# Reordering the front of the first adjacency pass: turns between e's chunks, another load order, and unread products

## The diff under test

Four things change, all in the first pass. VectorE turns and places the first units between the chunks of e, and for the first three units ScalarE places 8, GpSimd 7 and VectorE 1 of the 16 blocks instead of 6, 6 and 4. TensorE waits for the chunks of e one by one, and runs 18 products of 128 x 256 whose result is not read at three places of the first panel. The second panel takes its products in another order, and the first y is copied at unit 3 and not at unit 4. The pieces of chunks 1 and 3 are loaded later than before, in every panel, and the made pieces of the first two panels and the second panel's rows sooner.

```diff
--- before.py
+++ after.py
@@ -77,7 +77,13 @@
 
 TAKEN = [("loaded", 0, 0), ("made", 0, 0), ("made", 0, 2), ("loaded", 1, 0), ("made", 1, 0),
          ("made", 1, 2), ("loaded", 2, 0), ("loaded", 3, 0), ("made", 2, 0), ("made", 2, 2)]
+
+TAKEN_SECOND = [("loaded", 0, 0), ("loaded", 1, 0), ("made", 0, 0), ("made", 0, 2), ("loaded", 2, 0),
+                ("loaded", 3, 0), ("made", 1, 0), ("made", 1, 2), ("made", 2, 0), ("made", 2, 2)]
 SECOND_AFTER = [0, 1, 1, 1, 1, 1, 1, 1, 1, 2]
+
+
+SPINS = {0: 6, 4: 9, 8: 3}
 
 
 PIECE_ORDER = [0, 2, 4, 1, 3]
@@ -89,6 +95,12 @@
 ACT_BLOCKS = [(q, r) for q, r in BLOCKS if q ^ r == 2] + [(0, 3), (3, 0)]
 POOL_BLOCKS = [(q, r) for q, r in BLOCKS if q ^ r == 1] + [(1, 2), (2, 1)]
 BLOCKS_BEFORE_Y = 3
+
+
+FIRST_UNITS = 3
+FIRST_DVE_BLOCKS = [(3, 3)]
+FIRST_ACT_BLOCKS = [(q, r) for q, r in BLOCKS if q ^ r >= 2]
+FIRST_POOL_BLOCKS = [(q, r) for q, r in BLOCKS if q ^ r < 2 and (q, r) != (3, 3)]
 
 
 EARLY = 3
@@ -331,23 +343,32 @@
 
             def round_of_loads(k, first=0, last=False):
                 for u in range(first, SLOTS):
-                    ahead = [] if last and u == SLOTS - 1 else PIECE_ORDER
+                    pieces = [(k, u, c) for c in PIECE_ORDER[MADES:]]
+                    if not last or u < SLOTS - 1:
+                        pieces += [(k + (u + 1) // SLOTS, (u + 1) % SLOTS, c) for c in MADE]
                     for m in range(LOADS):
                         load_rows(k, u, m)
-                        for c in ahead[m:m + 1] if m < LOADS - 1 else ahead[m:]:
-                            load_piece(k + (u + 1) // SLOTS, (u + 1) % SLOTS, c)
-
-
-            for c in PIECE_ORDER[:MADES]:
+                        for piece in pieces[m:m + 1] if m < LOADS - 1 else pieces[m:]:
+                            load_piece(*piece)
+
+
+            for c in MADE:
                 load_piece(0, 0, c)
-                load_rows(0, 0, PIECE_ORDER.index(c))
+            for m in range(LOADS):
+                load_rows(0, 0, m)
+            load_piece(0, 1, MADE[0])
+            load_rows(0, 1, 0)
+            for m, c in enumerate(MADE[1:], start=1):
+                load_piece(0, 1, c)
+                load_piece(0, 0, PIECE_ORDER[MADES + m - 1])
+                load_rows(0, 1, m)
             for m in range(MADES, LOADS):
-                load_rows(0, 0, m)
+                load_rows(0, 1, m)
             for c in PIECE_ORDER[MADES:]:
-                load_piece(0, 0, c)
-            for c in PIECE_ORDER:
                 load_piece(0, 1, c)
-            round_of_loads(0, first=1)
+            for c in MADE:
+                load_piece(0, 2, c)
+            round_of_loads(0, first=2)
             with sp.Fori(1, ROUNDS - 1) as k:
                 round_of_loads(k)
             round_of_loads(ROUNDS - 1, last=True)
@@ -405,11 +426,12 @@
             nc.gpsimd.tensor_tensor(stacked[:, 0:D - 1], stacked[:, 0:D - 1],
                                     stacked[:, D - 1:D].to_broadcast([P, D - 1]), ALU.subtract).then_inc(ident_ready, 1)
 
+            pool.wait_ge(ident_ready, 4)
             for n in range(PANELS * MADES):
                 pool.wait_ge(blocks_turned, n + 1)
                 if n >= MADE_BUFFERS:
                     pool.wait_ge(made_used, n + 1 - MADE_BUFFERS)
-                for q, r in POOL_BLOCKS:
+                for q, r in FIRST_POOL_BLOCKS if n < FIRST_UNITS else POOL_BLOCKS:
                     last = nc.gpsimd.tensor_copy(quadrant_column(made_unit(n), r, q),
                                                  quadrant_column(blocks_of(n), q, r))
                 last.then_inc(pool_placed, 1)
@@ -472,10 +494,14 @@
                     act.wait_ge(blocks_turned, made_count(k, u, v) + 1)
                     if not isinstance(k, int) or n >= MADE_BUFFERS:
                         act.wait_ge(made_used, made_count(k, u, v) + (1 - MADE_BUFFERS))
-                for q, r in ACT_BLOCKS[first:end]:
+                blocks = ACT_BLOCKS
+                if isinstance(k, int) and k == 0 and n < FIRST_UNITS:
+                    blocks = FIRST_ACT_BLOCKS
+                    end = len(blocks) if end == len(ACT_BLOCKS) else end
+                for q, r in blocks[first:end]:
                     last = nc.scalar.copy(quadrant_column(made_unit(n), r, q),
                                           quadrant_column(blocks_of(n), q, r))
-                if end == len(ACT_BLOCKS):
+                if end == len(blocks):
                     last.then_inc(act_placed, 1)
 
             def copy_yt(done, parity):
@@ -493,7 +519,13 @@
                     before = u > 0 or not isinstance(k, int) or k > 0
                     for v in range(MADES):
                         n = u * MADES + v
-                        if v == 1 and before:
+                        if v == 0 and isinstance(k, int) and u == 1:
+                            place(k, n, 0, 1)
+                            copy_yt(1, 0)
+                            place(k, n, 1, BLOCKS_BEFORE_Y)
+                            copy_y(1)
+                            place(k, n, BLOCKS_BEFORE_Y, len(ACT_BLOCKS))
+                        elif v == 1 and before and not (isinstance(k, int) and u == 1):
                             copy_yt(k * SLOTS + u, u + 1)
                             place(k, n, 0, BLOCKS_BEFORE_Y)
                             copy_y(k * SLOTS + u)
@@ -575,7 +607,8 @@
             dve.wait_ge(scale_step, 4)
             dve.wait_ge(x_loaded, 16)
 
-            for c in range(CHUNKS):
+            def make_e(c):
+
                 dve.wait_ge(xw_ready, c + 1)
                 nc.vector.tensor_tensor(
                     rows(chunk(e_ht, c)), rows(acc[:, c, :]),
@@ -584,7 +617,6 @@
                 dve.wait_ge(xw_scaled, c + 1)
                 nc.vector.tensor_tensor(chunk(e_ht, c), chunk(e_ht, c), chunk(x_front, c),
                                         ALU.add).then_inc(e_ready, 1)
-
 
             def turn_blocks(k, n):
 
@@ -604,20 +636,35 @@
                 dve.wait_ge(blocks_turned, made_count(k, 0, n) + 1)
                 if not isinstance(k, int) or k > 0 or n >= MADE_BUFFERS:
                     dve.wait_ge(made_used, made_count(k, 0, n) + (1 - MADE_BUFFERS))
-                for q, r in DVE_BLOCKS:
+                for q, r in FIRST_DVE_BLOCKS if isinstance(k, int) and k == 0 and n < FIRST_UNITS else DVE_BLOCKS:
                     last = nc.vector.tensor_copy(quadrant_column(made_unit(n), r, q),
                                                  quadrant_column(blocks_of(n), q, r))
                 last.then_inc(dve_placed, 1)
 
-            def round_of_made(k, last=False):
-                for n in range(SLOTS * MADES):
+            def round_of_made(k, first=0, turned=MADE_BUFFERS, last=False):
+                for n in range(first, SLOTS * MADES):
+                    for ahead in range(turned, MADE_BUFFERS):
+                        turn_blocks(k, n + ahead)
+                    turned = MADE_BUFFERS
                     place(k, n)
                     if not last or n + MADE_BUFFERS < SLOTS * MADES:
                         turn_blocks(k, n + MADE_BUFFERS)
 
-            for n in range(MADE_BUFFERS):
-                turn_blocks(0, n)
-            round_of_made(0)
+            turn_blocks(0, 0)
+            make_e(0)
+            make_e(1)
+            place(0, 0)
+            turn_blocks(0, 1)
+            make_e(2)
+            turn_blocks(0, 2)
+            place(0, 1)
+            make_e(3)
+            make_e(4)
+            place(0, 2)
+            turn_blocks(0, 3)
+            place(0, 3)
+            turn_blocks(0, 4)
+            round_of_made(0, first=MADES + 1, turned=1)
             with dve.Fori(1, ROUNDS - 1) as k:
                 round_of_made(k)
             round_of_made(ROUNDS - 1, last=True)
@@ -708,7 +755,6 @@
                 pe.wait_ge(xt_copied, c + 1)
                 times_blocks(acc[:, c, :], xt, c, w_ui if c < USER_CHUNKS else w_ii, xw_ready)
 
-            pe.wait_ge(e_ready, CHUNKS)
 
             def first_product(u, c, t, pair, start, stop):
 
@@ -720,9 +766,18 @@
                                          start=start and i == 0, stop=stop and i == 1)
                 return last
 
+
+            def spin(times):
+
+                for _ in range(times):
+                    pe.matmul(bank_y[:, 2 * P:4 * P], ident[:, :], columns_sb[:, 0:2 * P], start=True, stop=True)
+
             def first_of_pair(k, u, at):
-                kind, m, t = TAKEN[at]
+                kind, m, t = (TAKEN_SECOND if isinstance(k, int) and k == 0 and u == 1 else TAKEN)[at]
                 start, stop = at == 0, at == len(TAKEN) - 1
+                if isinstance(k, int) and k == 0 and u == 0:
+                    spin(SPINS.get(at, 0))
+                    pe.wait_ge(e_ready, (LOADED[m][0] if kind == "loaded" else MADE[m]) + 1)
                 if kind == "loaded":
                     pe.wait_ge(rows_landed[(u * LOADS + m) % BUFFERS], rows_landings(k, u, m))
```

## What the kernel has to compute

```python
u = par_u[0] * par_u[1] * (diag_u[:, None] * x[:2048] @ W_u) + x[:2048]
i = par_i[0] * par_i[1] * (diag_i[:, None] * x[2048:] @ W_i) + x[2048:]
e = concatenate([u, i])
h = adj @ (adj.T @ e)
x1 = layernorm(x + layernorm(h) * gamma + beta + x)
XB = x1 @ B.T
mlp = tanh(concatenate([x1, t]) @ W1 + b1) @ W2 + b2
out = layernorm(x1 + mlp + adj @ XB - sum(adj, 1) * XB)
```

## Baseline

| | before |
|---|---|
| time, median of 3 runs | 609.39 us (608.22 to 609.86) |
| profiled execution | 608.93 us, its span 607.0 us |
| PE busy | 573.1 us (94%) |
| DVE, ACT, POOL busy | 359.8, 264.9, 274.8 us |
| DMA | 235.39 MB, mean 388 GB/s |
| chain that ended last | PE 83%, DMA 14% |
| DVE turn of a unit (L600) | 60 of 2311 ns |
| ACT copy of a block (L476) | 360 of 616 ns |
| POOL copy of a block (L413) | 360 of 673 ns |
| DVE copy of a block (L608) | 240 of 670 ns |
| PE idle before L718 products | 10.8 us + 4.0 us |

### Its profile

The page is one execution under the profiler, slowest core; times in us unless marked ns, Lnnn a source line. Parts: engine busy times, 40 slices in busy tenths (PEclk is TensorE's granted clock), DMA queues, the critical chain, the costliest instruction groups (busy, mean ns, idle before and its releaser), DMA issues.

```text
span 607.0 us, 9928 instructions
## 1 busy us (share of the span) xinstructions
PE 573.1 (94%) x3480; PEld 261.0 (43%) x3480; DVE 359.8 (59%) x628; ACT 264.9 (44%) x459; POOL 274.8 (45%) x396
## 2 busy tenths in 40 slices
PE   5369999999999999999999999999999999999993
PEld 5234455554555554555545454333443233333331
DVE  2988878788787889887879874257650000000035
ACT  2565766566666666675656675121121300000011
POOL 0575766676766666676667677500006000000023
PEclk9689999999999999999999999999999999999997
DMA  8999999999999999999999973569999999999993
GB/s 307 423 418 417 417 417 419 416 418 415 417 418 419 418 418 419 418 419 417 419 417 416 412 276 118 207 247 422 421 421 423 421 420 421 421 421 423 420 421 116
DMA packets 39053, 235.39 MB, mean 388 GB/s; under 512 B 4336, under 2 KB 4720, under 8 KB 15728
## 3 DMA queue, kind: packets, MB, share of 16 engines
q1 hardware_dynamic: 39024, 235.02, 94.6%
HBM read 233.69 MB, written 1.31 MB: 387 GB/s over the span
## 4 chain that ended last, share of the span: by engine, by line
PE 83%; DMA 14%; DVE 2%; ACT 1%; issue 0%; DVEq 0%
PE acc L750 28%; PE acc L810 20%; PE bank_a L718 15%; PE bank_v L718 13%; DMA ring<-in_adj 9%; DMA scratch<-in_adj_rows 4%; PE bank_y L759 2%; PE bank_y L697 1%; DMA ring<-in_x 1%; PE bank_v L851 1%; PE acc L859 1%; PE acc L690 1%; DVE e_ht L585 1%; PE bank_v L690 1%; DVE e_ht L580 1%; ACT e_ht L532 0%
## 5 line engine op out<-in xcount | busy, mean ns | idle before, releaser
L413 POOL COPY scratch<-scratch 32x512 f32<-32x512 f32 x360 | 242.2, 673 | 132.0 <-DVE scratch L600 64.6
L476 ACT COPY scratch<-scratch 32x512 f32<-32x512 f32 x360 | 221.7, 616 | 54.1 <-PE bank_a L718 20.5
L750 PE MATMUL acc<-ring,y_sb 128*64 128x512 f32 x800 | 202.2, 594 | 0.4 <-ACT y_sb L489 0.4
L810 PE MATMUL acc<-ring,scratch 128*64 128x512 f32 x776 | 170.8, 594 | 1.8 <-DMA ring<-in_adj 1.2
L600 DVE STREAM_TRANSPOSE scratch<-ring 128x2048 f32<-128x2048 f32 x60 | 138.6, 2311 | 54.5 <-ACT scratch L476 49.6
L608 DVE COPY scratch<-scratch 32x512 f32<-32x512 f32 x240 | 160.8, 670 | 5.9 <-PE bank_a L718 3.2
L718 PE MATMUL bank_v<-scratch,e_ht 128*64 128x256 f32 x800 | 105.1, 388 | 10.8 <-DVE scratch L608 7.4
L718 PE MATMUL bank_a<-scratch,e_ht 128*64 128x256 f32 x800 | 105.6, 386 | 4.0 <-DMA scratch<-in_adj_rows 4.0
L810 PEld LDWEIGHTS acc<-ring,scratch 128*64 128x64 f32 x776 | 54.2, 137 | 111.4 <-issue 104.0
L718 PEld LDWEIGHTS bank_v<-scratch,e_ht 128*64 128x64 f32 x800 | 57.3, 140 | 75.6 <-issue 48.2
L718 PEld LDWEIGHTS bank_a<-scratch,e_ht 128*64 128x64 f32 x800 | 57.0, 139 | 71.6 <-issue 52.2
(11 more groups left out here) (66 smaller groups left out, 195.8 us busy)
## 6 DMA issues: line engine op xcount, KB each, us to landing
ring<-in_adj SPq DMA_DIRECT2D x177, 1024.0 KB, 13.3
scratch<-in_adj_rows SPq DMA_DIRECT2D x80, 512.0 KB, 9.4
scratch<-in_adj SPq DMA_DIRECT2D x3, 1024.0 KB, 4.8
ring<-in_x SPq DMA_DIRECT2D x1, 1280.0 KB, 5.5
out_rows<-scratch SPq DMA_DIRECT2D x5, 256.0 KB, 2.0
scratch<-in_x SPq DMA_DIRECT2D x1, 1024.0 KB, 4.9
scratch<-in_x SPq DMA_DIRECT2D x1, 256.0 KB, 2.6
columns_sb<-in_columns SPq DMA_DIRECT2D x1, 181.5 KB, 5.3
```

The lines of the kernel that those rows point to most:

```text
L413: last = nc.gpsimd.tensor_copy(quadrant_column(made_unit(n), r, q), quadrant_column(blocks_of(n), q, r))
L476: last = nc.scalar.copy(quadrant_column(made_unit(n), r, q), quadrant_column(blocks_of(n), q, r))
L750: last = pe.matmul(acc[h * D:(h + 1) * D, c, :], y_sb[:, f * D:(f + 1) * D], piece(u, c, f, h), start=first and f == 0, stop=False, skip_g ...
L810: last = pe.matmul(acc[h * D:(h + 1) * D, c, :], weights[:, f * D:(f + 1) * D], early_piece(c, f, h) if early else piece(u, c, f, h), star ...
```

## Timing with the edit

Faster: a run takes 0.55% less time than it did.

| | before | after |
|---|---|---|
| time, median of 7 runs each | 609.37 us (608.22 to 610.0) | 605.93 us (605.23 to 607.15) |
| ratio | | 0.9945, 95% interval 0.9934 to 0.9956 |
| profiled execution | 608.93 us, span 607.0 us | 606.12 us, span 604.3 us |
| PE busy | 573.1 us | 578.8 us, 18 unread products in it |

The kernel is 3.44 us faster, 0.55% with the interval above.

What follows compares the result with a forecast made beforehand. TensorE's waits and low clock bound the first 60 us; then TensorE is full, and DMA in the second pass. The third panel starts near 57.7 instead of 62.43: 609.4 - 4.7 = 604.7 us, range 599.5 to 607.8.

Steps and rivals of the forecast that it cites:

- What is won at the front reaches the end whole: From 62.43 us on TensorE is full, then DMA in the second pass, so the 4.7 us won early shorten the whole time.
- A new wait for unit 5: Second panel: VectorE turns unit 6 before placing unit 5, which is ready at 50.4 us while TensorE wants it near 45.
- When unit 6's piece lands: Third panel's first piece, behind 17.4 MB in the queue at 306 GB/s to 15 us and 420 after, lands near 45.5 us.
- The first panel: First piece lands near 10.4 us, ScalarE's eight copies end near 17.7, and the panel's products end near 31 instead of 37.
- The half clock after the wait: After unit 5 is ready, a clock that has fallen again costs TensorE about 3 us before the third panel.
- 4.3 us of the forecast sum: Products left in the second panel once unit 5 is ready: two first and three parts of second ones, 5 x 0.86 us.
- The strongest way to be slower: Unit 6's piece lands some 4 us later, half clock lasts into the third panel, starting near 64; time 611 us; slower: 0.04.

## Review

### Why the prediction was right, and the terms that were mis-sized

Of each panel three units are made on the chip: VectorE turns the 32 x 32 blocks of a loaded piece, then three engines place them. Unit 5 is the last of the second panel, and unit 6 the first of the third.

**The cause.** The front became faster because TensorE starts the second panel at 33.4 us instead of 41.34, 7.9 us earlier: 4.0 us are the wait for that panel's rows, which now come sooner, and 3.9 the earlier end of the first panel (33.4 instead of 37.3). More than half of this is lost again at one place: VectorE, working in the order of its program, turns unit 6 before it places unit 5, and unit 6's piece lands at 48.16 us. TensorE waits 5.13 us and then works at half clock. What is left is 3.3 us at the start of the third panel (59.13 against 62.43), and 3.44 us in the time of the whole kernel (609.37 to 605.93 us, ratio 0.9945 with interval 0.9934 to 0.9956). With unit 5 placed before unit 6 is turned, and nothing else changed, the kernel took 602.7 us, ratio 0.9897 to the kernel before: that order alone costs 0.0048 of the time, 2.9 us.

**"What is won at the front reaches the end whole": right.** In all eight traces the time from the start of the fourth panel to the end of the span is nearly the same, while that start moves over 9 us:

| kernel | fourth panel starts, us | span, us | difference, us |
|---|---|---|---|
| before | 80.38 | 607.0 | 526.6 |
| changed | 77.09 | 604.3 | 527.2 |
| changed, unit 5 placed first | 74.01 | 600.7 | 526.7 |
| before, with the new load order | 77.50 | 604.3 | 526.8 |
| the same, unit 5 placed first | 76.78 | 604.1 | 527.3 |
| changed, with the old load order | 83.23 | 610.2 | 527.0 |
| changed, no unread products | 76.72 | 603.7 | 527.0 |
| changed, more unread products at the wait | 76.00 | 604.0 | 528.0 |

The differences lie within 0.7 us, and within 1.4 us with the last one, whose profiled execution lost 0.8 of the 1.1 us by which its fourth panel starts sooner than the changed kernel's; why stays open. In the changed kernel TensorE is busy for all of 66 to 380 us, so nothing there can take up an earlier start.

**A new wait for unit 5: right in place and size, by two errors of one size.** It was forecast as TensorE wanting the unit near 45 us and having it at 50.4, a wait of 5.4 us; the trace has 47.95, 53.08 and 5.13. Both ends came some 3 us late, which is why the wait itself came out right.

**When unit 6's piece lands: mis-sized by 2.7 us.** The forecast counted 17.4 MB up to and with this piece and took the rates of the kernel before, 45.5 us; it landed at 48.16. The rates were nearly right (305 GB/s to 15 us, then 412 to 425 in each 5 us): 17.4 MB had moved by 45.8 us. The sum put the landing at that moment, and it came 2.4 us later. The kernel before showed such a lag already: the second panel's first rows stand behind 14.8 MB, which had moved by 39.3 us, and TensorE could start on them at 41.34, 2.0 us later. The two views, of what moved up to 39.3 us in the kernel before and up to 45.8 us in the changed one:

```profile
DMA packets 2715, 14.81 MB, mean 377 GB/s; under 512 B 291, under 2 KB 675, under 8 KB 1299
...
DMA packets 3302, 17.44 MB, mean 381 GB/s; under 512 B 358, under 2 KB 742, under 8 KB 1766
```

What the lag consists of can be told in part. At the end of the first pass a load of 1024 KB is issued at 368.09 us to a queue that stands empty, and takes 4.8 us to its landing, near 372.9. The line among the issues on the page of the changed kernel (what, count, size, us to landing), and the stretches around it (DMA share and GB/s are the last two figures):

```profile
scratch<-in_x SPq DMA_DIRECT2D x1, 1024.0 KB, 4.8
```

```profile
368.00:369.00 1.00, 1.00 (x10) 0.55 (x8) 0.31 (x1) 0.36 (x2) 0.29 (x1) 1.00 0.00 0
369.00:372.25 3.25, 3.25 (x24) 1.58 (x22) 2.32 (x4) 3.19 (x6) 3.08 (x5) 1.00 0.94 323
372.25:373.00 0.75, 0.75 (x8) 0.37 (x6) 0.00 (x0) 0.17 (x1) 0.71 (x2) 1.00 0.01 0
```

It moves nothing for 0.9 us, then its bytes until about 372.2, and lands less than 1 us after them. So of the lag of 2.4 us some 1 us may be completion; the rest would be bytes of later loads that moved ahead of the last ones of this piece, which no run here separates. The Trainium skill, "DMA: Bandwidth & Descriptors", under "Anatomy of one DMA", puts a fixed cost of about 2.0 us beside bytes / 436e9 for each transfer and most of it into completion, for transfers that GpSimd issues. An estimate by that page is 4.4 us for such a load; the trace has 4.8 for this one, which SyncE issues, and less than half of what is not its 2.5 us of bytes at 420 GB/s lies behind its last byte.

**The first panel: right in kind, 2.4 us short.** Forecast to end near 31 us, it ended at 33.4. The same term is at its head: the first piece was expected at 10.4 and its turn began at 11.75, 1.0 us after its 2.7 MB had moved, so that ScalarE's eight copies ended at 19.1 and not at 17.7. The 18 unread products took 8.5 us and not 7.7. This cost nothing in the end, since the wait for unit 5 stood behind it and took it up. Just that shows when the unread products are left out: the second panel starts 1.1 us sooner, the wait for unit 5 grows from 5.13 to 5.90 us, the third panel starts only 0.4 us sooner, and the kernel took 606.6 us, ratio 0.9963 (0.9948 to 0.9978).

**The half clock after the wait: right in kind, too large.** The forecast had 3 us. Behind the wait the granted clock is 0.78 from 50 to 55 us, and the same eight product records take 1.98 us where they take 1.08 at full clock. Kept busy with ten unread products through the wait, TensorE had clock 1.00, needed 4.5 instead of 6.05 us to the third panel, and the kernel took 604.12 us, ratio 0.9916 (0.9898 to 0.9933). So the half clock costs 1.5 us in the trace and some 1.8 us in the time. Measured against the 4.3 us of the forecast sum it is 6.05 - 4.3 = 1.75 us, 1.25 less than forecast. This and the late landing of 2.7 us oppose each other: 2.7 - 1.25 = 1.4 us, by which the third panel starts later than forecast (59.13, not 57.7) and the gain is smaller (3.4, not 4.7). That the two errors have opposite signs is luck.

**The share of the parts.** The load order is the part that the gain cannot do without: with the old load order in the changed kernel TensorE waits 8.33 us for the second panel's rows, has clock 0.50 from 40 to 50 us, and the kernel took 611.34 us, ratio 1.0039 (1.0026 to 1.0051), slower than before any change. The other parts, above all turning blocks between e's chunks, only brought TensorE sooner to a place where it had to wait anyway. Its clock is then back later, which costs 1.4 of the 2.8 us by which the third panel starts later than in the kernel before; 0.7 us are first rows that come later, and 0.7 us a second wait, for the second rows, which the new order of products wants sooner. But the load order needs the other parts too, in a way that the prediction did not see: with it alone the second panel's second rows can be issued only at 31.68 us instead of 22.54, since their buffer is still in use, and DMA falls to 170 GB/s between 30 and 35 us. That kernel took 606.74 us, ratio 0.999 (0.9959 to 1.0021), with three of ten runs above 610 us: no clear gain. With unit 5 placed before unit 6 is turned in both, all parts give 0.9897 and the load order alone 0.9959: here the other parts are worth 0.6%, 3.8 us. Without that swap the profiled executions of the two took 606.12 and 606.10 us, so in these two the wait for unit 5 takes it all up; by the ratios (0.9945, and 0.999 with an interval up to 1.0021) the size of what is hidden stays open. Which of them (the turns between the chunks, the division of the blocks, the unread products, the order of products, the first y) carries it was not tried apart, but for the unread products, and these only where the wait for unit 5 stood behind them.

The strongest way to be slower (the piece some 4 us later, the half clock into the third panel) did not come: the piece was 2.7 us later than forecast, and the clock was back at 1.00 from 60 us on.

### What to carry to other kernels

When a change lets an engine start early, look for the next thing that it must wait for; here an engine that runs in program order had a step that waits for DMA ahead of a step whose data lay ready, and swapping the two won nearly as much (2.9 us) as the whole change (3.4 us). Loads moved ahead in the queue are of use only if their buffers are free by then. A shorter stretch ahead of a fixed arrival only lengthens the idle time, and TensorE's clock can be lost on top: the same parts gave 0.9945 with the early loads and 1.0039 without them. And when a landing is forecast from the bytes ahead of it, the trace at hand shows how far behind its bytes a landing comes: here 2.0 us in the kernel before, which was left out of the forecast.

### What the runs showed of the hardware

- TensorE's granted clock went from 1.00 to its lower level (0.50, half of the 2.4 GHz) around idle times of 8.33, 5.13 and 4.02 us, and it fell around one of 2.02 us too, where the stretch behind shows 0.68. That last one was not expected; the next panel took 19.75 us instead of 17.95.
- Unread products through a wait of 5 us kept the clock at 1.00 and won 1.8 us; the same sort of products through the first panel, where the waits are shorter, won nothing that the interval shows (ratio 0.9963 without them, 0.9945 with them).
- A load of 1024 KB to an empty queue took 4.8 us, with 0.9 us before its bytes moved and less than 1 us behind them. In the full queue a load landed 2.0 us (kernel before, 14.8 MB ahead) to 2.4 us (changed kernel, 17.4 MB) after as many bytes had moved as stand in the order up to and with it, while the first piece, with 2.7 MB, landed 1.0 us after.
